# Writing out the engine loops of expert tiles, dense parts and output addition in a four-layer transformer kernel

### Which function is being tuned?

```python
x = x + tanh(g_xattn[l]) * attention_l(layernorm(x), ctx)
x = x + tanh(g_ffn[l])   * ffn_l(layernorm(x))
```

```python
h = act(tokens @ W1[expert] + b1[expert])
y = (h @ W2[expert] + b2[expert]) * probability
```

### What does the change do?

The tile loop, the loops of both dense parts, the loop of the output stores and the loop of the output additions are written out as straight code. Counters and addresses that came from the loop register are constants now. The expert number is still loaded into a register once per tile and engine; the table of loaded numbers is no longer emptied every eight tiles, and drops only the oldest entry.

```diff
     def staged(eng, step):
         known = {}
-        for c in range(-2, 8):
+        for c in range(-2, tiles + 2):
             step(Tile(0, c), known)
-        with eng.Fori(0, (tiles - 16) // 8) as i:
-            known = {}
-            for u in range(8):
-                step(Tile(i, 8 + u), known)
-        known = {}
-        for c in range(tiles - 8, tiles + 2):
-            step(Tile(0, c), known)
+            known.pop(c - 2, None)
...
-            for c in (0, 4, 8, 12):
+            for c in range(0, tiles, 4):
                 load(Tile(0, c))
-            with sp.Fori(0, (tiles - 16) // 8) as i:
-                load(Tile(i, 16))
-                load(Tile(i, 20))
...
-            with dve.Fori(0, loads // 2) as i:      # combine
+            for i in range(loads // 2):
...
-                with sp.Fori(0, NBLK) as i:         # feed_forward, stores
+                for i in range(NBLK):
...
-            with pe.Fori(0, NBLK // 2) as i:        # feed_forward
+            for i in range(NBLK // 2):
...
-            with act.Fori(0, NBLK // 2) as i:
+            for i in range(NBLK // 2):
...
-            with dve.Fori(0, NBLK // 2) as i:
+            for i in range(NBLK // 2):
```

### What does the profiler show before the change?

How to read it: one execution, slowest core, us unless ns; L and a number is a source line. 1 busy time by engine, 2 the same in 40 slices (tenths; PEclk the granted TensorE clock), 3 DMA queues, 4 the chain that set the end, 5 groups by cost and what they waited for, 6 DMA issues and landing times. The chain is left out here.

```text
span 1710.9 us, 41528 instructions
## 1 busy us (share of the span) xinstructions
PE 1256.8 (73%) x14170; PEld 1021.0 (60%) x14170; DVE 1040.0 (61%) x2557; ACT 818.9 (48%) x2300; POOL 550.3 (32%) x710
## 2 busy tenths in 40 slices
PE   4998996674999077650571999995079289999878
PEld 3886775454999066540461788874079256666646
DVE  5786774442555656642246688865035579999733
ACT  2554443323666056420340555542046169999843
POOL 3221210573445035405451333320634132222100
PEclk8999995787999578855785899995579679999979
DMA  6109500111221320001224100000121310000001
GB/s 202 33 21 165 92 2 1 35 49 56 64 64 53 101 96 16 1 1 37 73 65 141 52 14 13 12 2 1 45 60 58 111 30 12 10 12 10 2 13 37
DMA packets 100758, 79.48 MB, mean 46 GB/s; under 512 B 11504, under 2 KB 94448, under 8 KB 99696
## 3 DMA queue, kind: packets, MB, share of 16 engines
q1 hardware_dynamic: 91632, 58.86, 13.6%
q0 software_dynamic: 8960, 18.43, 3.2%
HBM read 46.71 MB, written 30.55 MB: 45 GB/s over the span
## 5 line engine op out<-in xcount | busy, mean ns | idle before, releaser
L269 ACT ACTIVATE big<-bankS 128x1024 f32<-128x1024 f32 x128 | 131.0, 1023 | 187.4 <-PE bankS L336 187.4
L1342 POOL DMA_INDIRECT outputs<-big,places x152 | 147.7, 971 | 182.6 <-DVE big L1375 179.3
L1392 ACT ACTIVATE key_on<-bankS,b 128x128 f32<-128x128 f32 x528 | 152.9, 368 | 105.2 <-PE bankS L1410 104.1
L1355 DVE COPY big<-w_big 128x512 f32 (+1 forms) x152 | 60.2, 396 | 214.0 <-PEq L1271 93.5
L185 DVE TENSOR_REDUCE xnT<-bankS 128x8 f32<-128x1024 f32 x128 | 156.4, 1222 | 33.1 <-PE bankS L329 33.0
L1410 PE MATMUL bankS<-key_on,big 128*128 128x128 f32 x1056 | 154.8, 289 | 15.1 <-issue 6.7
L329 PE MATMUL bankS<-kz,two 32*128 32x256 f32 x1024 | 153.6, 419 | 9.4 <-ACT two L298 5.1
L1404 PE MATMUL bankT<-ident,big 128*128 128x128 f32 x152 | 43.6, 291 | 153.2 <-DMA big<-rows_in 152.5
L550 ACT ACTIVATE big<-big,top 128x128 f32<-128x128 f32 x512 | 152.8, 389 | 2.6 <-DVE top L473 2.6
L1410 PEld LDWEIGHTS bankS<-key_on,big 128*128 128x128 f32 x1056 | 136.3, 200 | 27.2 <-issue 18.6
L336 PE MATMUL bankS<-two 32*128 32x256 f32 x1024 | 147.8, 406 | 2.8 <-issue 1.7
(11 more groups left out here) (294 smaller groups left out, 3182.3 us busy)
## 6 DMA issues: line engine op xcount, KB each, us to landing
big<-rows_in SPq DMA_DIRECT2D x38, 258.0 KB, 2.7
big<-outputs SPq DMA_DIRECT2D x16, 512.0 KB, 4.0
rows_in<-key_neg SPq DMA_DIRECT2D x5, 1548.0 KB, 15.7
ctxT<-in_ctxT SPq DMA_DIRECT2D x96, 64.0 KB, 1.8
w_big<-in_w SPq DMA_DIRECT2D x2, 2304.0 KB, 11.2
w_big<-in_w SPq DMA_DIRECT2D x2, 2048.0 KB, 10.4
outputs<-big,places POOLq DMA_INDIRECT x152
rows_in<-key_neg SPq DMA_DIRECT2D x2, 1032.0 KB, 19.9
```

Source lines behind the costliest of these rows:

```text
L269: nc.scalar.activation(B.probsT[n % 2][:, pair * 1024:(pair + 1) * 1024], ST[:], ACT.Exp).then_inc(expd, 1)
L1342: nc.gpsimd.indirect_dma_start(core.outputs, bass.IndirectOffsetOnAxis(ap=core.places[:, t:t + 1], axis=0), X.y[:, t % 8 * D:(t % 8 + 1) * ...
L1392: last = nc.scalar.activation(X.hT[t.in8 % 4][:, k * P:(k + 1) * P], S[t.slot][:, k * P:(k + 1) * P], w.act, bias=w.b1[:, bass.ds(e * C + ...
```

### How long did it take before?

| | value |
|---|---|
| time, median of 3 | 1712.12 us |
| the profiled execution's own time | 1712.66 us |
| its span | 1710.9 us |
| TensorE matmul busy | 1256.8 us (73%) |
| VectorE busy | 1040.0 us (61%) |
| ScalarE busy | 818.9 us (48%) |
| GpSimd busy | 550.3 us (32%) |
| instructions recorded | 41528 |
| expert scatters (line 1342) | 152, 971 ns each |
| idle of GpSimd before them | 182.6 us, 179.3 of it until VectorE's bias addition (line 1375) |

### What was expected?

Expert tiles were taken as bound by the distance between scatters (1.90 us in layer 0, 1.26 in layer 1). Savings in tiles, last dense part and output additions summed to 24.5 us, giving 1688 us, range 1679 to 1701.

### Did it help?

The kernel now needs 1.4% less time.

The kernel with its loops written out took 1686.99 us (median of four runs, 1684.15 to 1691.8), against 1711.9 us of the kernel before in the same comparison. The ratio is 0.9863 with a 95% interval of 0.9845 to 0.9881, so 23.5 us (20.4 to 26.5) are gone by the ratio and 24.9 us by the medians. The profiled execution of the changed kernel took 1691.8 us, the longest of the four, with a span of 1690.0 us: 20.9 us shorter than the span before.

A forecast was written before the change was run, and what follows sets the result against it.

The forecast's parts named there:

- The tiles would give 8.5, 9 and 3.5 us in layers 0, 1 and 2: Expert tiles: writing out the loop saves about 8.5 us in layer 0, 9 in layer 1, 3.5 in layer 2.
- even steps set against the measured turn of eight: Expert tiles: eight take 16.41 and 13.63 us in layers 0 and 1, against 15.2 and 10.1 in even steps.
- the edges at both ends: Layer 1's expert tiles: edges at both ends called dearer, without own size, within the layer's about 9 us.
- An edge consists of branches, reloaded numbers and a pipeline that refills: Expert-tile loop: these make up the edge, 1.2 us per eight tiles in layer 0 and 3.5 in layer 1.
- The last dense part would give about 2.5 us, 0.6 us at each edge: Last dense part: products make 4.2 of a 4.86 us ScalarE gap; an edge returns 0.6 us, 2.5 with entry.
- The first dense part would give nothing: First dense part: no gain, since 64 GpSimd dispatches at 1.27 us each outlast it.
- The additions of outputs would give about 1 us: Additions of outputs: writing out their loop gives about 1 us.
- Instruction fetch could fail to keep up with straight code: Expert tiles: 0.35 us lost on each of 152, 53 us, kernel near 1740 us; chance of slower 0.04.

### Why the predicted time held, and which of its steps did not

The main cause of the gain is the edge of the expert-tile loop on VectorE. With VectorE alone put back into the loop of eight, the three spans from first to last scatter add up to 278.2 us, against 279.7 us before and 257.1 us with everything straight: 21.1 of 22.5 us come back by that one engine. With TensorE alone looped they are 257.2 us, with ScalarE alone 257.0 us. The whole kernel agrees: 1711.9 us before, 1687.0 us after, and 1709.5 us in the one run with VectorE's loop back.

Each point below starts with a step of the prediction, in bold, except the third, which is about a question that the prediction left.

- **The tiles would give 8.5, 9 and 3.5 us in layers 0, 1 and 2.** They gave 8.8, 10.6 and 3.2 us. The method, even steps set against the measured turn of eight, held. Straight code in layer 1 steps at 1.30 us (50.53 us over 39 steps), as assumed, so what was undersized is the sum of the edges there. The prediction's three turns of 3.5 us, less the longer step, already make 9 us, so the edges at both ends, which it called dearer, went in as nothing. Before, the span was 12.0 us above 39 steps of 1.26 us (61.12 - 49.1), mostly at four edges: 2.2 us at the entry, 3.5 us at each of two turns' ends and 2.1 us at the exit. Straight code keeps 1.4 of the 12.0 us.
- **An edge consists of branches, reloaded numbers and a pipeline that refills.** The first two are there, but the step named no engine, left out the register arithmetic, and a refill was seen in no run apart from VectorE's delay. It is VectorE's edge, and it is not the branch alone. Three extra loads per edge, put back in straight code, cost 1.7, 4.1 and 0.7 us, 6.5 us in all. A loop of one turn on VectorE with nothing reloaded cost 0.9, -0.2 and 0.2 us. The real loop cost 7.3, 10.3 and 3.5 us, 13.7 us more than the two together. It also has what neither of them has: counters and addresses worked out in registers ahead of every load and wait, and the jump back. The records of layer 0 show the order of size: the next bias addition comes after 1.90 us in straight code, 2.45 us with the loads alone, 2.98 us at the loop's entry, where the register arithmetic is added but no jump back, and 3.13 to 3.22 us at a turn's end. So the arithmetic weighs more than the jump. No run had one without the other, so how the 13.7 us of all three layers divide isn't measured. That a delay first uses up VectorE's slack, and only what lies on top reaches the scatter, is argued from the one-turn loops, whose 0.24 us of counters left the even step at 1.90 us.
- **Why layer 1 pays three times as much per edge.** Its scatters step at GpSimd's own pace of 1.26 us, and VectorE issues two copies, one addition and one load within that, so it has less slack than at 1.90 us. With VectorE alone looped, GpSimd's waits at and behind an edge are 2.25, 1.06, 0.57 and 0.85 us in layer 0, the last two shorter than the usual 0.93 us: part of the delay is won back. In layer 1 they are 2.28, 1.07, 0.70 and 0.61 us, all above the usual 0.30 us, and nothing is won back. To this comes TensorE's clock. In the stretches between the first and the last scatter of layer 1, the columns being TensorE matmul, weight load, VectorE, ScalarE and GpSimd busy, granted clock, DMA share and GB/s, the kernel before shows:

```profile
834.50:895.70 61.20, 49.23 (x333) 41.69 (x332) 29.25 (x122) 30.14 (x108) 37.85 (x40) 0.94 0.24 72
```

With the loads alone put back in straight code, and then with VectorE alone looped:

```profile
821.60:876.30 54.70, 46.36 (x334) 38.68 (x332) 30.09 (x122) 29.86 (x108) 38.26 (x40) 1.00 0.27 81
```

```profile
830.50:891.40 60.90, 49.04 (x333) 41.62 (x331) 29.29 (x122) 30.00 (x108) 37.82 (x40) 0.94 0.24 73
```

The granted clock is 1.00 (2.4 GHz) wherever the edges are short, and 0.94 on average with the loop on VectorE. TensorE's timeline right after an edge of that last kernel shows where:

```profile
850.77 0.50 PE L1414 MATMUL bankS<-key_on,big 128*128 128x128 f32 x3
...
851.50 0.68 PE L1421 MATMUL bankO<-big,key_on 128*128 128x128 f32 x4 [0.23 <-issue]
...
853.49 1.19 PE L1414 MATMUL bankS<-key_on,big 128*128 128x128 f32 x4 [1.20 <-ACT key_on L1390]
...
854.47 1.06 PE L1421 MATMUL bankA<-big,key_on 128*128 128x128 f32 x4
...
857.16 0.61 PE L1414 MATMUL bankS<-key_on,big 128*128 128x128 f32 x4
```

  After a gap of 1.20 us four records of products take 1.19 and 1.06 us, nearly twice the 0.68 and 0.61 us of elsewhere; less than four us later they are fast again. The granted clock of just this stretch is 0.50, the lower level of 1.2 GHz:

```profile
853.40:856.40 3.00, 2.91 (x14) 2.94 (x15) 1.28 (x5) 0.90 (x3) 1.23 (x3) 0.50 0.22 67
```

  Such a stretch of 3.4 us follows both turns' ends of layer 1, in this kernel and in the kernel before, and no other edge; in layers 0 and 2 the average stays at 1.00 in every kernel. Over five scatters the two turns' ends of layer 1 cost 3.5 us each and the entry, without slow stretch and without jump back, 2.3 us. In layer 0 the same difference is 0.2 us. That leaves an estimate of about 1 us for the clock at each of the two, some 2 of the 10.3 us; no run tested it.
- **The last dense part would give about 2.5 us, 0.6 us at each edge.** The term came out at 1.6 us and its reason failed. Sixteen products of 0.21 us and a wide one were worked out as 4.2 us of a pause of 4.86 us; the pause is 4.84 us in straight code. A pair of blocks takes 14.60 instead of 14.69 us, so the edge was worth 0.09 us. The records of TensorE in that pause show what was undersized: the sixteen products, two records each, take 3.68 us (0.23 us each) instead of 3.4, the wide one ends 1.02 us later instead of 0.84, and 0.05 us before them and 0.10 us behind them go to handing over. The rest of the 1.6 us lies at the start (the fifth activation comes 20.56 instead of 21.27 us after the norm) and behind the last activation (9.6 instead of 10.1 us).
- **The first dense part would give nothing.** From the norm ahead of it to the first weight copy of the tiles it is 139.7 us against 139.9 us. The 64 dispatches of GpSimd still outlast it: the last starts at 394.0 us, when VectorE has long made the part's last addition (374.7 us).
- **The additions of outputs would give about 1 us.** They gave 1.28 us: -0.3, 1.0 and 0.6 us in the three layers.
- **Instruction fetch could fail to keep up with straight code.** It did not. Over 72 tiles of straight code the steps of layer 0 stay at 1.89 or 1.90 us, but for three pairs of about 2.0 us and the shorter last four. More code was fetched: the instruction queues moved 2.53 MB instead of 2.18 MB. The page's rows of the two instruction queues (packets, MB, share of 16 engines), first before and then after the change:

```profile
q8 instruction: 101, 1.65, 0.4%
q14 instruction: 65, 0.53, 0.1%
```

```profile
q8 instruction: 115, 1.88, 0.5%
q14 instruction: 80, 0.65, 0.1%
```

The sum was 24.5 us and the medians show 24.9 us. The step that was mis-sized downwards is layer 1's tiles (9 for 10.6 us); the one whose reason was wrong is the dense part's edge (2.5 for 1.6 us); the two offset each other in part. That 1688 us was forecast and 1687.0 us measured is closer than the method allows, and in so far luck: single runs of one kernel lie up to 7.7 us apart.

A load into a register costs time here because of where it stands. In the records of the straight kernel the load of the next number follows directly on a bias addition in 117 of 152 cases; in 116 of them it starts 25 ns after the addition has started, and never earlier. The wait of such an addition stands in a record of the sequencer ahead of it (FUSED_REGOPS, 57 ns), and so does the register arithmetic, so the sequencer doesn't get past it before the wait is over, and all loads behind it queue up in series. The Trainium skill, on its page "Perfetto Trace Analysis", section "DVE / Act Engine Instruction (TENSOR_ADD, Activation, etc)", says that the sequencer can fetch the next instruction as soon as the last has been pushed into the wait queue, ahead of its semaphores. Where an instruction carries its own wait, the trace agrees: with the loads put back in straight code, a load starts at 433.032 us, 0.28 us ahead of the TENSOR_SCALAR (433.313 us) that stands before it in the program. The additions, whose operand is addressed by a register, carry no wait of their own.

### What carries over to other kernels?

Where an engine loop runs a software pipeline, look at each engine's share of the edge and not at the branch: on TensorE, which loads nothing into registers, and on ScalarE, which loads one number per tile either way, the loop alone was free here (within 0.2 us over 152 tiles), while VectorE, which loaded numbers again at each edge, paid nearly all of it (21.1 of 22.5 us). Values loaded by tiles still in work have to survive the edge; three reloads of about 0.6 us in series delay whatever waits for that engine. To size the gain, set the measured turn against as many even steps of the same body; a pause that was only computed from products of other rows, as in the dense part, isn't yet an edge.

### What did the hardware show beyond that?

The pieces of an edge, taken one by one, did not predict the whole: 6.5 us for the loads, 0.9 us for one-turn loops, but 21.1 us for the real loop, which adds register arithmetic and jumps back.

An attention whose code never changed takes different times. The first one lasted 245.9 us before, 244.6 us after the change, 239.1 us in the run with the loads put back and 251.0 us in the run with loops of one turn. Averaged over the whole of it, the granted clock seems not to explain that; the run with 251.0 us and then the run with 239.1 us show:

```profile
18.70:269.70 251.00, 227.78 (x3618) 181.97 (x3618) 172.01 (x302) 114.67 (x260) 57.66 (x71) 0.97 0.41 77
```

```profile
18.70:257.80 239.10, 217.57 (x3618) 175.12 (x3618) 171.45 (x302) 114.89 (x260) 57.64 (x71) 0.96 0.40 81
```

The average hides it. In both runs fourteen of the 32 sequences, from the first to the fifteenth division of line 176, take the same 88.5 us. But the first division starts at 56.4 us in the slower run and at 47.5 us in the faster one, 8.9 of the 11.9 us. Up to there the same products of TensorE take almost twice as long in the slower run, shown first:

```profile
26.11 2.08 PE L329 MATMUL bankS<-kz,two 32*128 32x256 f32 x8 [0.93 <-POOL kz L242]
```

```profile
25.73 1.13 PE L329 MATMUL bankS<-kz,two 32*128 32x256 f32 x8 [0.93 <-POOL kz L242]
```

The trace has readings of the clock only from 47.5 us on in the slower run and from 25.4 us on in the faster one, and where there is none the column reads 1.00. The trace of the kernel before has readings there. The same group of products takes 1.13 us at 25.80 us and 2.08 us at 28.25 us, where the granted clock falls to 0.50:

```profile
28.25 2.08 PE L329 MATMUL bankS<-kz,two 32*128 32x256 f32 x8 [0.34 <-DVE xnT L185]
```

```profile
28.00:45.00 17.00, 15.31 (x69) 11.24 (x70) 6.49 (x9) 5.70 (x15) 3.35 (x4) 0.50 0.57 227
```

So the 8.9 us are how long TensorE stayed at the lower level (1.2 GHz) at the start. Why one execution left it 22 us earlier, and where the other 3 us went, was not tested. The third attention shows the same: it took 4.8 us longer after the change, and the granted clock over its first 30 us was 0.66 before and 0.52 after. Such differences are as large as half the effect under study, so a stretch between two fixed events of the timeline was a far better measure for these experiments than the whole time.
